# Placing differences and probabilities with transfers from SP's queue

### What is the reference?

```python
neigh = gather(feats, inds)                          # 10 neighbours of each point, 4 orderings
gf = concatenate([broadcast(center), neigh - center], axis=-1)
qh = gf_permuted.astype(float16).astype(float32)     # (B*N, k=10, heads, 32)
scores = einsum('bihd,bjhd->bhij', qh, qh) / sqrt(32)
attn = softmax(scores, axis=-1)                      # 10 x 10 for each point and head
out = einsum('bhij,bjhd->bihd', attn, qh) @ W_lin.T + b_lin
```

### What was edited?

The four copies of a piece into `qbd` become four transfers from SP's queue, each 32 partitions x 43 runs of 64 bytes. The logits are exponentiated once, into a new tile `pw`, and twelve transfers, each 10 partitions x 1,720 bytes, place them in `px`, whose layout changes from slots of 32 columns to three planes of 430; `px` is cleared once by a transfer from the zero half of `qbd`. The late loads of weights move from SP's to ScalarE's queue. `px` is scratch in the sorting stage, so two scratch tiles move to `hm` and `hn`.

```diff
+PX_DMA = 16 * 4 * PB
+        pw = sb("pw", [P, 2 * NC])
...
+            def block_diagonal(g):
+                wait_windows(sp, g)
+                if g >= 2:
+                    sp.wait_ge(s_ready, g - 1)
+                for h in range(4):
+                    sp.dma_start(view(qbd, 32 * h, 32, (g % 2) * BLOCKS * P + SLOT * h, [[P, BLOCKS], [1, SLOT]]),
+                                 view(qc, 32 * h, 32, (g % QBUF) * COLS, [[SLOT, BLOCKS], [1, SLOT]])).then_inc(bd_ready[g % 2], 16)
+
+            def block_probabilities(g):
+                sp.wait_ge(spread_ready, g + 1)
+                if g >= 2:
+                    sp.wait_ge(h_ready, 3 * (g - 1))
+                for h in range(4):
+                    for p in range(PB):
+                        p0 = 32 * h + p * K
+                        sp.dma_start(view(px, p0, K, ((g % 2) * PB + p) * NC, [[1, NC]]),
+                                     view(pw, p0, K, (g % 2) * NC, [[1, NC]])).then_inc(px_ready[g % 2], 16)
+
+            sp.wait_ge(pads_set, 11)
+            block_diagonal(0)
+            sp.wait_ge(weights_ready, 2 * M)
+            sp.wait_ge(late_weights_ready, 2 * M)
+            sp.dma_start(px[:, :], qbd[:, BLOCKS * P:].bitcast(F32)).then_inc(px_cleared, 16)
+            sp.wait_ge(px_cleared, 16)
+            for t in range(LAST_STEP + 1):
+                if piece_at(t - 2) is not None:
+                    block_probabilities(piece_at(t - 2))
+                if piece_at(t + 1) is not None:
+                    block_diagonal(piece_at(t + 1))
...
-            def front(g, h):
-                wait_windows(act, g)
-                if g >= 2:
-                    act.wait_ge(s_ready, g - 1)
-                act.activation(view(qbd, 32 * h, 32, (g % 2) * BLOCKS * P + 32 * h, [[P, BLOCKS], [1, SLOT]]),
-                               view(qc, 32 * h, 32, (g % QBUF) * COLS, [[SLOT, BLOCKS], [1, SLOT]]),
-                               ACT.Copy).then_inc(bd_act_ready, 1)
...
                 act.wait_ge(logit_ready, g + 1)
                 if g >= 2:
-                    act.wait_ge(h_ready, 3 * (g - 1))
-                o = CONST_AT["off"][0]
-                for j in range(PB):
-                    act.activation(view(px, 0, P, (g % 2) * COLS + j * K, [[SLOT, BLOCKS], [1, K]]),
-                                   view(pn, 0, P, 0, [[K, BLOCKS], [1, K]]), ACT.Exp,
-                                   bias=cst[:, o + j:o + j + 1]).then_inc(spread_ready, 1)
+                    act.wait_ge(px_ready[g % 2], PX_DMA * (g // 2))
+                act.activation(pw[:, (g % 2) * NC:(g % 2 + 1) * NC], pn[:], ACT.Exp).then_inc(spread_ready, 1)
...
-            def front(g, h):
-                wait_windows(dve, g)
-                if g >= 2:
-                    dve.wait_ge(s_ready, g - 1)
-                v.tensor_copy(view(qbd, 32 * h, 32, (g % 2) * BLOCKS * P + 32 * h, [[P, BLOCKS], [1, SLOT]]),
-                              view(qc, 32 * h, 32, (g % QBUF) * COLS, [[SLOT, BLOCKS], [1, SLOT]]))\
-                 .then_inc(bd_dve_ready, 1)
...
             def scores(g):
-                pe.wait_ge(bd_act_ready, 2 * (g + 1))
-                pe.wait_ge(bd_dve_ready, 2 * (g + 1))
+                pe.wait_ge(bd_ready[g % 2], 64 * (g // 2 + 1))
...
                 if j == 0:
-                    pe.wait_ge(spread_ready, 3 * (g + 1))
+                    pe.wait_ge(px_ready[g % 2], PX_DMA * (g // 2 + 1))
...
-                    a = (g % 2) * COLS + (t0 + t) * SLOT
-                    last = mm(z_ps[p0:p0 + oc, t * PB * K:(t + 1) * PB * K], w, px[:, a:a + PB * K],
+                    a = (g % 2) * PB * NC + (t0 + t) * K
+                    last = mm(z_ps[p0:p0 + oc, t * PB * K:(t + 1) * PB * K], w,
+                              view(px, 0, P, a, [[NC, PB], [1, K]]),
                               start=True, stop=True)
```

More of the change, by code:

```diff
@@ L191, in perceiver_layer @@
         px_halves = px[:, :].bitcast(BF16)
-        src2, *junk = (px_halves[:, i * N:(i + 1) * N] for i in range(3))
+        src2 = px_halves[:, 0:N]
+        junk = [t[:, 0:N // 2].bitcast(BF16) for t in (hm, hn)]
         junk_sign = [gs[:, 0:256].bitcast(BF16), gs[:, 256:512].bitcast(BF16)]
@@ L294, in perceiver_layer @@
         q_first_ready = sem("q_first_ready")
-        bd_act_ready = sem("bd_act_ready")
-        bd_dve_ready = sem("bd_dve_ready")
+        bd_ready = [sem("bd_even_ready"), sem("bd_odd_ready")]
         s_ready = sem("s_ready")
@@ L307, in perceiver_layer @@
         part0_ready = sem("part0_ready")
+        px_ready = [sem("px_even_ready"), sem("px_odd_ready")]
+        px_cleared = sem("px_cleared")
         v_ready = sem("v_ready")
@@ L355, in wait_features @@
             if g >= QBUF:
-                eng.wait_ge(bd_act_ready, 2 * (g - QBUF + 1))
-                eng.wait_ge(bd_dve_ready, 2 * (g - QBUF + 1))
+                eng.wait_ge(s_ready, g - QBUF + 1)
                 eng.wait_ge(v_ready, value_chunks(g - QBUF + 1))
@@ L531, in sorted_features, with late_loads @@
                                ACT.Copy).then_inc(fs_ready, 1)
+            def late_loads():
+                act.wait_ge(gathered, 2 * B)
+                act.dma_start(fuse_sb, fuse).then_inc(ld_late, 16)
+                act.dma_start(moe1_sb, moe1).then_inc(ld_late, 16)
+                act.dma_start(moe2_sb, moe2).then_inc(ld_late, 16)
+                act.dma_start(moe3_sb, moe3).then_inc(ld_late, 16)
+                act.wait_ge(sorted_ready, 2 * B)
+                for b in range(B):
+                    act.dma_start(xr[b * C:b * C + C, :], x[:, b, :]).then_inc(ld_x_rows, 16)
             def centre_part(lb):
@@ L607, in _ @@
             centre_part(0)
-            for h in range(2):
-                front(0, h)
             for t in range(LAST_STEP + 1):
@@ L621, in _ @@
                         evacuate(third, j)
-                    if fresh(t - 1):
-                        front(now, j)
                 if second is not None:
@@ L632, in _ @@
                     exps(last)
+                if feats == 2 * B - 1:
+                    late_loads()
                 if third is not None and not urgent:
@@ L636, in _ @@
                     first_of_three(now)
-                if ahead is not None and not fresh(t):
-                    front(ahead, 0)
-                    front(ahead, 1)
                 if feats and not urgent:
@@ L954, in logits @@
                 if g >= 1:
-                    dve.wait_ge(spread_ready, 3 * g)
+                    dve.wait_ge(spread_ready, g)
                 v.scalar_tensor_tensor(pn[:], sc[:, (g % 2) * NC:(g % 2) * NC + NC], SCALE, lr[:], ALU.mult,
@@ L1058, in _ @@
             first_windows(0)
-            front(0, 2)
-            front(0, 3)
             for i in RANKS_LATER[1]:
@@ L1104, in _ @@
                         first_windows(g)
-                if ahead is not None and not fresh(t):
-                    front(ahead, 2)
-                    front(ahead, 3)
                 if t in FEATURES_AT and lb is None:
@@ L1122, in _ @@
                             count_below(16 + i, later_bank(i))
-                if fresh(t):
-                    front(ahead, 2)
-                    front(ahead, 3)
             def row_stats(src, at):
```

### What did one profiled run look like?

How to read it: one execution, slowest core, us unless ns; L and a number is a source line. 1 busy time by engine, 2 the same in 40 slices (tenths; PEclk the granted TensorE clock), 3 DMA queues, 4 the chain that set the end, 5 groups by cost and what they waited for, 6 DMA issues and landing times. The chain is left out here.

```text
span 395.5 us, 8348 instructions
## 1 busy us (share of the span) xinstructions
PE 288.8 (73%) x3436; PEld 179.1 (45%) x3436; DVE 280.5 (71%) x689; ACT 149.2 (38%) x243; POOL 86.6 (22%) x69
## 2 busy tenths in 40 slices
PE   0201875376778886978886879999999862999873
PEld 0200334132555554555554666778677510534230
DVE  5988995948757768757688758898858764458134
ACT  1000462555238875339874237665443100010000
POOL 9400933231132420133310133311000001000010
PEclk9999999558569999599999889999999555699967
DMA  7400000000000000000000063000340240000000
GB/s 219 184 0 0 0 2 2 0 2 0 2 3 2 2 2 2 2 2 5 2 2 0 3 254 115 2 2 2 93 169 2 86 173 0 0 2 0 0 0 14
DMA packets 2418, 13.35 MB, mean 34 GB/s; under 512 B 710, under 2 KB 902, under 8 KB 1740
## 3 DMA queue, kind: packets, MB, share of 16 engines
q1 hardware_dynamic: 2380, 12.82, 8.9%
HBM read 12.69 MB, written 0.13 MB: 32 GB/s over the span
## 5 line engine op out<-in xcount | busy, mean ns | idle before, releaser
L1416 PE MATMUL z_ps<-px,vt 128*32 128x30 f32 (+1 forms) x1376 | 74.1, 213 | 9.8 <-ACT hs L597 5.1
L1416 PEld LDWEIGHTS z_ps<-px,vt 128*32 128x32 f32 (+1 forms) x1376 | 68.9, 130 | 26.8 <-issue 17.0
L906 DVE STREAM_TRANSPOSE vt<-v_ps 128x512 f32<-128x512 f32 (+1 forms) x72 | 44.2, 644 | 16.6 <-PE v_ps L1392 16.3
L1392 PE MATMUL v_ps<-qc,wv 128*128 128x512 f16 (+1 forms) x216 | 52.7, 374 | 3.9 <-DVE vt L906 3.0
L457 POOL TENSOR_TENSOR md<-mx,cst 128x430 f32<-128x430 f32 x16 | 19.4, 1213 | 119.3 <-DVE mx L919 119.3
L547 ACT ACTIVATE qbd<-qc 32x1376 f16<-32x1376 f16 x32 | 43.1, 1347 | 5.8 <-DVE qc L934 5.2
L597 ACT ACTIVATE hs<-z_ps 32x480 f32<-32x480 f32 (+3 forms) x48 | 25.0, 522 | 52.6 <-PE z_ps L1416 52.3
L367 POOL TENSOR_TENSOR qc<-fs,f 128x1290 f16<-128x1290 f32 x12 | 34.8, 2899 | 27.0 <-ACT fs L530 27.0
L581 ACT ACTIVATE px<-pn,cst 128x430 f32<-128x430 f32 x48 | 27.9, 645 | 10.0 <-DVE pn L956 9.8
L947 DVE COPY qbd<-qc 32x1376 f16<-32x1376 f16 x32 | 27.6, 863 | 1.2
L917 DVE SCALAR_TENSOR_TENSOR sc<-s_ps,cst,sc 128x430 f32<-128x430 f32 x32 | 21.3, 665 | 9.5 <-ACT sc L557 8.8
(11 more groups left out here) (274 smaller groups left out, 426.3 us busy)
## 6 DMA issues: line engine op xcount, KB each, us to landing
gate_sb<-in_gate SPq DMA_DIRECT2D x1, 2496.0 KB, 8.8
qbd<-in_up SPq DMA_DIRECT2D x1, 2496.0 KB, 9.4
vt<-in_ffn2a SPq DMA_DIRECT2D x1, 2304.0 KB, 8.4
oh<-in_fuse SPq DMA_DIRECT2D x1, 1792.0 KB, 6.9
oh<-in_moe SPq DMA_DIRECT2D x1, 1024.0 KB, 9.5
upgate_sb<-in_upgate SPq DMA_DIRECT2D x1, 512.0 KB, 3.6
cst<-in_consts SPq DMA_DIRECT2D x1, 417.0 KB, 4.0
oh<-in_moe SPq DMA_DIRECT2D x1, 320.0 KB, 7.9
```

What stands on the lines that cost most here:

```text
L906: v.transpose(view(vt, 0, P, at, [[oc, n], [1, SLOT]]), v_ps[:, (c % 2) * 512:(c % 2) * 512 + n * SLOT]).then_inc(vt_ready, 1)
L1392: last = mm(v_ps[:, (c % 2) * 512:(c % 2) * 512 + n * SLOT], wv[:, w:w + P], qc[:, o:o + n * SLOT], start=part == 0, stop=part == 2)
L1416: last = mm(z_ps[p0:p0 + oc, t * PB * K:(t + 1) * PB * K], w, px[:, a:a + PB * K], start=True, stop=True)
```

### How fast was the old version?

| | |
|---|---|
| time, median of 3 runs | 396.4 us (396.36 to 396.49) |
| profiled execution, span | 395.5 us |
| TensorE matmul busy | 288.8 us (73%) |
| VectorE busy | 280.5 us (71%) |
| ScalarE busy | 149.2 us (38%) |
| GpSimd busy | 86.6 us (22%) |
| `qbd` copies: ScalarE x32, VectorE x32 | 43.1 us, 27.6 us |
| exponentials into `px`, ScalarE x48 | 27.9 us |
| DMA packets | 2418, 13.35 MB |

### What did the forecast say?

The prediction took the DMA queue to set a period of about 17 us: (17 - 9.7) x 16 = +117 us, less a few at layer changes, about 510 us; it forecast 508 us, range 450 to 600.

### Faster or slower?

Change in run time: +27.0%.

The changed kernel takes 503.4 us (501.31 to 506.58) against 396.44 us in the same session, a ratio of 1.2695 (95% interval 1.2641 to 1.2749): 107 us slower. Times are medians of all executions of a kernel, while a ratio leaves out those that ran in a slower state, over 1.5% above the fastest.

The account below looks back on a forecast made before the run.

Parts of the forecast that it names:

- The loop through the probabilities: Per piece, exponential through issues, landing, attention matmuls and evacuation to the next exponential: 13.1 us instead of 9.5, +58 us, 454 us.
- the landing: End of the twelve transfers into `px`: a small transfer lands 2.3 us after its issue.
- Eleven issues ahead of the last: SP's transfers after an exponential: each issue holds SP about 0.5 us with its gap, 5.5 us in the loop.
- the way from the attention matmuls to the next exponential: On ScalarE the next exponential stands behind the evacuations of the attention matmuls, 4.7 us after them.
- The 64-byte packets as the limit: DMA queue: 344 neighbour-difference packets per engine and piece, 15.5 us with 1 us for probabilities, setting the period.
- a guessed factor of two to three: Packet cost: 0.103 us for 1.8 KB on average, estimated at 0.03 to 0.06 us for 64 bytes, 10 to 20 us a piece.
- The relief of ScalarE and VectorE: Four placement copies (2.72 us ScalarE, 1.76 us VectorE) and two of three exponentials go; little of this comes back.
- the likely case: Whole kernel slower, chance 0.97, 508 us; neither ScalarE nor VectorE sets the period alone.
- a queue period of 17 us: DMA queue, and no engine, sets about 17 us a piece: +117 us over 16 pieces, about 510 us.
- the prediction's two sums: Whole kernel: 454 us from the loop with serial issues, about 510 us from the packets in the queue.

### Why the direction and the time came out, and which steps behind them were wrong

**The cause.** The kernel is 107 us slower because twelve transfers into `px` are issued one after another between a piece's exponential and its attention matmuls. An issue holds SP for 0.76 us, and TensorE, which works in a fixed order, idles 4 to 8 us in 13 of the 16 pieces until the last has landed, 79.7 us in all. With 120 rows a piece sent in three transfers instead of twelve (with rows in the wrong planes, so not a kernel to use) the wait was 1.7 us in all and the kernel took 395.4 us, against 396.9 before the change. With the block diagonal alone moved to transfers it took 391.4 us; with the probabilities alone, 498.6 us. TensorE's clock is part of the loss, behind the same wait: with small matmuls that filled most of it, in 13 pieces, and the twelve transfers as they were, the kernel came back by 13 of the 107 us.

**The loop through the probabilities: right in kind, too short.** The prediction had a loop from the exponential over issues, landing, attention matmuls and evacuation back to the next exponential as 13.1 us a piece; it is 16.7 us in layer one. The exponential (0.6) and the landing (2.3 forecast, 2.1 found) were sized well. Two terms were not. Eleven issues ahead of the last cost 8.3 us, not 5.5, since 0.5 us was read from one store of 128 KB to memory and these copies inside the core's memory hold SP for 0.76 us each. And the way from the attention matmuls to the next exponential is 5.65 us in layer one, not 4.7: the idle time lets TensorE's granted clock fall to 0.50, and 32 matmuls then take 1.91 us instead of 1.20. In layer two that way grows from 5.94 us (271.30 to 277.24) to 9.39 us (323.97 to 333.36), and the period from about 12 to 20.4 us. The prediction had neither the clock nor a separate sum for layer two. The three stretches of this loop add up in both layers: 0.6 + 8.3 + 2.1 us for exponential, issues and landing, and the way back, 5.65 or 9.4 us.

**The 64-byte packets as the limit: wrong.** The prediction said that 344 packets an engine would take 15.5 us a piece and that the queue would set a period of 17 us. They take 10.5 ns each, 3.6 us a piece, in time that TensorE spends on other work. Scaling down from packets of 1.8 KB by a guessed factor of two to three was the failed step; the factor is ten (103 against 10.5 ns). With all these packets and without the transfers of the probabilities the kernel took 391.4 us, less than before. The Trainium skill ("DMA: Bandwidth & Descriptors", section "Why small descriptors are slow (HBM only)") says that transfers within the on-chip memory are spared the penalty of small descriptors. This case's trace agrees only in part: a packet of 64 bytes takes 10.5 ns, but 64 B / 10.5 ns x 16 engines is 98 GB/s, while the loads at the start of the kernel before moved up to 439 GB/s.

**The relief of ScalarE and VectorE: undersized.** The prediction gave it nearly nothing in the likely case. With the block diagonal alone by transfer the period of layer one falls from 9.5 to 8.4 us and the kernel by 5.5 us, part being lost again at layer changes, where scores wait for `qbd` (2.49 us at one of them). In the changed kernel the relief buys nothing, as its engines wait for the probabilities: with the copies left on ScalarE and VectorE and only the probabilities moved, the kernel took 498.6 us, about 5 us less than with both.

**The total.** 508 us was forecast and 503.4 measured, but for a reason that is only half there: a queue period of 17 us that does not exist stood in for a loop of 16.7 us in layer one and 20.4 us in layer two that was summed too short. Of the prediction's two sums, the one that rested on the true mechanism said 454 us, so that the total came within 5 us was luck.

### What carries over to other kernels?

A placement by transfers is priced by its issues first: issues times the time that one holds the queue, plus one landing, and all of it counts if a matmul waits at the end and the next exponential stands behind that matmul. Here nine issues fewer were worth the whole loss, while 5504 packets in four issues cost nothing where they had a period's time to land and no other transfers were issued. Whether the twelve transfers would do when shared between two queues, or whether a usable placement can be had in three, no run here shows. A wait that left TensorE idle for 4 to 8 us was paid a second time in its clock, so a loop that goes through both should be summed with the slower matmuls.

### What did the runs show of the hardware?

- A transfer of 10 partitions x 1,720 bytes within the on-chip memory held SP for 0.71 us (0.76 from start to start), one of 32 x 43 runs of 64 bytes for 0.86 us at the median (0.61 to 3.70), and the loads at the start of the kernel for 0.32 to 0.60 us. So the 1376 runs of a block-diagonal transfer mostly added little to its issue.
- Packets of 64 bytes within the on-chip memory took 10.5 ns each on a DMA engine, against 103 ns for loads of 1.8 KB on average.
- After an idle time of 4 to 8 us the first attention matmuls ran at a granted clock of 0.50 (1.2 GHz). Filling this wait with small matmuls kept the clock at 2.4 GHz only in part of the pieces: in layer one 32 attention matmuls took 1.20 us after a gap of 1.76 us and 1.83 us after one of 1.79 us, in layer two 3.23 instead of 2.05 us after one of 1.50 us, so the gap's length alone does not tell which.
- Attention matmuls whose moving operand is three runs of ten columns in three planes took as long at full clock as those that read 30 adjacent columns: 0.88 us for 22 in both kernels.
